# A delta-rule attention layer with experts: two level products merged, a narrower middle inverse level, one softplus, an even Q projection, new orders

## The diff under test

Seven things change together.

- Level 0 of part L has no product of its own. ScalarE copies the odd keys, undecayed, into a new slot of FL (`take_odd`), and the level 1 product moves 128 columns, both slots; the level 0 result is taken from it by ScalarE, the level 1 result by VectorE.
- The middle inverse level (5) keeps its operand packed, so that `x_(5)` loads 66 weight columns; `copy_x(5)` puts the result into place with two small copies.
- The softplus of the decay was Abs, Relu, Exp, 1+, Ln on ScalarE, one operation on VectorE and two on GpSimd; it is one Softplus activation.
- The Q projection wrote 4 and 512 columns into two banks; it writes 256 and 260.
- The top 2 of the router are found by rank and not by index.
- Two VectorE waits within the block inverse are put later.
- The lists of every engine have new orders, the first two and last three heads have lists of their own.

```diff
-        xh, xl = (sb(n, [P, HALVES, KT, TH], FR) for n in ("xh", "xl"))
+        xh, xl = (sb(n, [P, KT, HALVES * TH], FR) for n in ("xh", "xl"))
...
-        FL = sb("FL", [P, 2, 1, C, P])
+        FL = sb("FL", [P, 2, 2, C, P])
...
+        XM = sb("XM", [P, HALVES, C * HALF + WIDER])
...
+        q_ps = TH - QHALF + TAPS
...
+        def middle(s, at=0, n=C * HALF):
+            at += (s * HIGH + 1) * C * P
+            return NTK[:, at:at + n]
...
@@ ScalarE
             def take_first(h):
-                act.wait_ge(lvl_mm[L], lev(h, 0))
                 wait(act, low_out[L], 16 * h)
+                act.wait_ge(lvl_mm[L], lmm(h, 1, L))
                 _, right = pairs(NTlo[:, L], 1)
-                nc.scalar.copy(right, LV[L][:, 0:C * HALF].rearrange("p (b m n) -> p b m n", b=C, n=1)).then_inc(kk_done[L], 1)
+                nc.scalar.copy(right, quad(LV[L])[:, :, 0:HALF].unsqueeze(3)).then_inc(first_done, 1)
+            def take_odd(n):
+                act.wait_ge(silu_done, cv(n, CK))
+                wait(act, lvl_mm[L], lmm(n - 2, 1, L))
+                _, kept = pairs(FL[:, n % 2, ODD], 2)
+                odd = kd[:, L].rearrange("p b (m r two) -> p b m r two", r=2, two=2)[:, :, :, :, 1]
+                nc.scalar.copy(kept, odd).then_inc(odd_done, 1)
...
-                nc.scalar.activation(fsp[:, s, 1], A[0][:], ACT.Abs, bias=dtb[:, n:n + 1]).then_inc(f_abs, 1)
-                nc.scalar.activation(fsp[:, s, 0], A[0][:], ACT.Relu, bias=dtb[:, n:n + 1]).then_inc(f_relu, 1)
...
-                nc.scalar.activation(fsp[:, s, 1], fsp[:, s, 1], ACT.Exp, scale=-1.0).then_inc(f_exp, 1)
...
-                nc.scalar.activation(A[0][:], fsp[:, s, 1], ACT.Identity, bias=1.0).then_inc(f_w1, 1)
...
-                nc.scalar.activation(fsp[:, s, 2], fsp[:, s, 1], ACT.Ln, bias=1.0).then_inc(f_ln, 1)
+                nc.scalar.activation(fsp[:, s], A[0][:], ACT.Softplus, bias=dtb[:, n:n + 1]).then_inc(f_soft, 1)
...
-                if l < LEVELS - 1:
+                if l == LOW:
                     nc.scalar.copy(XL[:, s], narrow(TI[s])).then_inc(x_done[s], 1)
+                elif l < LEVELS - 1:
+                    n = 1 << l
+                    for m in range(HALF // n):
+                        at = (2 * m + 1) * n
+                        ins = nc.scalar.copy(XM[at:at + n, s, 0:C * HALF], TI[s][m * n:(m + 1) * n, 0:C * HALF])
+                    ins.then_inc(x_done[s], 1)
...
@@ TensorE
                 if x == CQ:
-                    with_x(qtail_ps, n, at, L, slice(TH - TAPS, TH))
+                    with_x(A[1][:, TH - QHALF:], n, at, slice(TH - TAPS, TH - TAPS + QHALF))
+                    with_x(A[2][:, 0:QHALF + TAPS], n, at, slice(TH - TAPS + QHALF, HALVES * TH)).then_inc(proj_done, 1)
...
                 if s == L:
-                    wait(pe, f_sub, half(n - 1, F))
+                    wait(pe, gate_done, n)
                     wait(pe, acc_done, 2 * (n - 3))
                 else:
-                    pe.wait_ge(f_relu, half(n, L))
+                    pe.wait_ge(f_soft, half(n, L))
                 with_xfg(n, WF, s).then_inc(f_proj, 1)
...
             def level(l, h, s):
                 n = 1 << l
-                x = 2 if s == F else 1
+                x = 2 if s == F or l == 1 else 1
...
-                right = decayed(h, s).rearrange("p x b (m two n) -> p x b m two n", two=2, n=n)[:, :, :, :, 1, :]
+                moving = FL[:, h % 2] if l == 1 and s == L else decayed(h, s)
+                right = moving.rearrange("p x b (m two n) -> p x b m two n", two=2, n=n)[:, :, :, :, 1, :]
                 rows = left_rows(l)
                 for b in range(C):
                     ins = mm(LV[s][0:rows, b * x * HALF:(b + 1) * x * HALF], KR[:, h % 2, s, b, 0:rows], right[:, :, b])
...
             def x_(l, h, s):
                 for b in range(C):
-                    if l < LEVELS - 1:
-                        ins = mm(narrow(TI[s])[:, b], NT[:, s, l - LOW, b], left[:, b])
+                    if l == LOW:
+                        ins = mm(narrow(TI[s])[:, b], NT[:, s, 0, b], left[:, b])
+                    elif l < LEVELS - 1:
+                        ins = mm(narrow(TI[s])[0:WIDE, b], middle(s, b * HALF, WIDE), left[:, b])
...
@@ TensorE's list, the start
-            for h in range(-1, H):
+            betas()
+            proj_f(0, L)
+            proj(0, CK)
+            proj_f(0, F)
+            proj(0, CV)
+            level(1, 0, L)
+            proj(0, CQ)
+            proj_g(0)
+            level(2, 0, L)
...
@@ and within its loop (p = h - 1, o = h - 2)
-                level(0, h, L)
...
                 level(1, h, L)
+                if h > 2:
+                    out_(h - 3, 1)
                 y_(o, 5)
                 proj(h, CQ)
+                level(2, h, L)
                 u_(o, 5)
+                proj_f(n, L)
                 turn_k(p, F)
-                proj_f(n, L)
+                x_(4, p, L)
                 s_(o, 5)
-                level(2, h, L)
+                x_(4, p, F)
                 y_(o, 6)
-                x_(4, p, L)
-                x_(4, p, F)
-                proj_f(n, F)
+                turn_qk(h, KL)
+                t_(4, p, L)
+                turn_qk(h, KF)
                 u_(o, 6)
```

More of the change, by code:

```diff
@@ L619, in _ @@
             w_rest(0)
-            for h in range(-1, H):
-                n, p = h + 1, h - 1
[L623 to L628, removed]
+            init(0, L)
+            level(0, 0, L)
+            w_rest(1)
+            level(1, 0, L)
+            pair_blocks(1, 0, L)
+            pair_blocks(2, 0, L)
+            level(2, 0, L)
@@ new lines, in _ @@
+            pair_blocks(3, 0, L)
+            init(0, F)
+            pair_blocks(4, 0, L)
+            pair_blocks(1, 0, F)
+            pair_blocks(5, 0, L)
+            level(0, 0, F)
+            columns(0)
+            level(1, 0, F)
+            pair_blocks(2, 0, F)
+            pair_blocks(3, 0, F)
+            level(2, 0, F)
+            pair_blocks(4, 0, F)
+            level(3, 0, L)
+            pair_blocks(5, 0, F)
+            pair_blocks(6, 0, L)
+            level(3, 0, F)
+            level(4, 0, L)
@@ new lines, in _ @@
+            level(4, 0, F)
+            level(5, 0, L)
+            w_rest(2)
+            level(5, 0, F)
+            init(1, L)
+            level(6, 0, L)
+            pair_blocks(1, 1, L)
+            level(0, 1, L)
+            pair_blocks(2, 1, L)
+            pair_blocks(6, 0, F)
+            level(1, 1, L)
+            level(6, 0, F)
+            init(1, F)
+            pair_blocks(1, 1, F)
+            pair_blocks(3, 1, L)
+            pair_blocks(4, 1, L)
+            level(0, 1, F)
+            level(2, 1, L)
@@ L658, in _ @@
-                pair_blocks(2, h, L)
+                level(2, h, L)
+                pair_blocks(3, h, L)
+                init(h, F)
+                pair_blocks(1, h, F)
+                pair_blocks(4, h, L)
+                level(0, h, F)
+            pair_blocks(2, H - 3, F)
+            columns(H - 3)
+            level(1, H - 3, F)
+            pair_blocks(5, H - 3, L)
+            level(2, H - 3, F)
+            pair_blocks(3, H - 3, F)
+            level(3, H - 3, L)
+            pair_blocks(4, H - 3, F)
@@ new lines, in _ @@
+            init(H - 2, F)
+            pair_blocks(3, H - 2, L)
+            pair_blocks(6, H - 3, F)
+            pair_blocks(1, H - 2, F)
+            level(0, H - 2, F)
+            pair_blocks(4, H - 2, L)
+            columns(H - 2)
+            level(1, H - 2, F)
+            level(2, H - 2, L)
+            level(2, H - 2, F)
+            pair_blocks(5, H - 2, L)
+            pair_blocks(2, H - 2, F)
+            level(3, H - 2, L)
+            pair_blocks(6, H - 2, L)
+            pair_blocks(3, H - 2, F)
@@ new lines, in _ @@
+            take_first(0)
+            silu(0, CV)
+            tap(0, CQ)
+            init_kr(0, F)
+            gate(0)
+            silu(0, CQ)
+            squares(0, KL)
+            squares(0, KF)
+            squares(0, QF)
+            f_s(1, L)
+            copy_nbt(0)
+            tap(1, CK)
+            f_s(1, F)
+            w_top(2)
+            f_d(1, L)
+            f_d(1, F)
+            raise_blocks(0)
+            silu(1, CK)
+            tap(1, CV)
+            init_kr(1, L)
@@ new lines, in _ @@
+            take_odd(1)
+            lower_t(0)
+            copy_krt(0, L)
+            gate(1)
+            silu(1, CV)
+            take_first(1)
+            init_kr(1, F)
+            tap(1, CQ)
+            copy_x(4, 0, L)
+            silu(1, CQ)
+            squares(1, KL)
+            copy_krt(0, F)
+            squares(1, KF)
+            copy_x(4, 0, F)
+            f_s(2, L)
+            squares(1, QF)
+            copy_x(5, 0, L)
+            for h in range(2, H - 2):
+                n, p, o = h + 1, h - 1, h - 2
+                if h > 2:
+                    copy_u(h - 3, 7)
+                if h > 2:
```

(265 more changed lines are left out.)

951 lines of the change are left out of this document (638 added, 313 removed).

## The computation

```python
q, k, v = (short_conv_silu(x @ w) for w in (q_w, k_w, v_w))          # 16 heads of 128, 4 taps
gk = -exp(A_log)[:, None] * softplus(x @ f_w1 @ f_w2 + dt_bias)
beta = sigmoid(x @ b_w)
q, k = l2norm(q) * Dk ** -0.5, l2norm(k)
def step(S, inp):                                                      # token by token, per head
    S = S * exp(g_t)[..., None]
    err = v_t - einsum('bhk,bhkv->bhv', k_t, S)
    S = S + b_t[..., None, None] * (k_t[..., None] * err[..., None, :])
    o_t = einsum('bhk,bhkv->bhv', q_t, S)
o = rmsnorm(o) * o_norm_w * sigmoid(x @ g_w1 @ g_w2 + g_b2)
x = layernorm(x + o @ o_w)
x = layernorm(x + routed_experts(x, top 2 of 16) + shared_expert(x))
```

## The kernel as it stood

| what | before |
|---|---|
| measured time, median of 3 (range) | 997.18 us (996.21 to 998.78) |
| profiled execution, span of the slowest core | 998.2 us |
| spans of the eight cores | 990.0 to 998.2 us |
| TensorE busy | 902.9 us, 90% |
| GpSimd busy | 695.7 us, 70% |
| VectorE busy | 686.3 us, 69% |
| ScalarE busy | 561.5 us, 56% |
| TensorE busy in 0 to 25, 25 to 55, 55 to 110 us | 11.88, 23.71, 42.83 us |
| granted TensorE clock in these three | 0.96, 0.69, 0.84 |
| TensorE waits from 110 to 795 us, largest two | 23.7 us for ScalarE's U, 9.0 us for VectorE's R |
| mean of the other two 512-column products of a projection (`xh,whl` and `xl,whh`) | 410 and 409 ns |
| chain that ended last | PE 74%, DVE 7%, issue 7%, ACT 4%, DMA 4%, POOL 3% |

### Profiler output for the unedited kernel

One profiled execution on the slowest core, in us unless ns is written; L12 is line 12 of the kernel. 1 busy time (PEld: TensorE's weight loads), 2 busy tenths in 40 slices (PEclk: granted clock), 3 DMA queues, 4 the chain that ended last, 5 costly groups with the idle time before them and its releaser, 6 DMA issues.

```text
span 998.2 us, 20296 instructions; the slowest of 8 cores (990.0 to 998.2 us)
## 1 busy us (share of the span) xinstructions
PE 902.9 (90%) x6816; PEld 820.8 (82%) x6816; DVE 686.3 (69%) x1579; ACT 561.5 (56%) x1239; POOL 695.7 (70%) x979
## 2 busy tenths in 40 slices
PE   4786989898989898989999999999999998987995
PEld 1666979897989898989898989898988987876884
DVE  4447675859595868586868586868685876334997
ACT  1755656657675767566667576757675651222331
POOL 4478786778787888787888788878887876121441
PEclk9787979899999999999999899999998999997998
DMA  4203030212121212112221222122212121510200
GB/s 112 64 12 78 17 82 12 56 30 56 44 57 43 55 46 56 44 52 49 52 48 52 49 52 49 52 49 52 49 52 49 31 49 31 181 48 1 79 17 21
DMA packets 112357, 50.48 MB, mean 51 GB/s; under 512 B 53248, under 2 KB 107648, under 8 KB 112256
## 3 DMA queue, kind: packets, MB, share of 16 engines
q1 hardware_dynamic: 112256, 49.20, 19.5%
HBM read 37.06 MB, written 12.12 MB: 49 GB/s over the span
## 4 chain that ended last, share of the span: by engine, by line
PE 74%; DVE 7%; issue 7%; ACT 4%; DMA 4%; POOL 3%; SPq 0%; POOLq 0%; DVEq 0%; ACTq 0%
PE a L1542 25%; PE ch L1542 11%; PE lvF L1542 11%; PE lvL L1542 8%; PE tiL L1542 7%; PE tiF L1542 7%; PE a L1628 2%; DMA scr_A<-NTK 1%; PE a L1649 1%; DMA blk<-scr_A 1%; DVE tiF L1191 1%; DMA R<-in_xT 1%; DVE tiF L1199 1%; DVE tiL L1203 1%; DVE bY L1194 1%
## 5 line engine op out<-in xcount | busy, mean ns | idle before, releaser
L603 POOL TENSOR_TENSOR NTK<-NTK,PB 128x256 f32<-128x256 f32 x192 | 125.9, 656 | 98.1 <-issue 85.9
L1040 DVE SCALAR_TENSOR_TENSOR pre<-a,const,pre 128x1023 f32<-128x1023 f32 (+1 forms) x144 | 157.8, 1096 | 21.8 <-ACT pre L740 21.0
L1542 PE MATMUL lvF<-FF,NTK 128*128 128x128 f32 (+3 forms) x896 | 129.0, 290 | 6.7 <-DVE AT L1105 2.9
L1542 PEld LDWEIGHTS lvF<-FF,NTK 128*128 128x128 f32 (+3 forms) x896 | 115.6, 187 | 10.8 <-issue 6.0
L1542 PE MATMUL lvL<-FL,NTK 128*128 128x64 f32 (+3 forms) x896 | 110.6, 269 | 6.7 <-ACT NTK L832 4.7
L877 ACT COPY U<-ch 128x128 f32<-128x128 f32 x128 | 34.2, 268 | 144.4 <-PE ch L1542 144.1
L1542 PEld LDWEIGHTS lvL<-FL,NTK 128*128 128x128 f32 (+3 forms) x896 | 105.8, 190 | 10.2 <-POOL FL L573 5.3
L606 POOL TENSOR_TENSOR FF<-FF,PB 128x512 f32<-128x512 f32 x96 | 107.8, 1123 | 0.0
L1542 PE MATMUL a<-xh,whh 128*128 128x512 f32 (+1 forms) x192 | 78.8, 410 | 1.7 <-DVE pre L1040 1.7
L1542 PE MATMUL ch<-U,KRt 128*128 128x128 f32 x224 | 53.6, 323 | 27.0 <-ACT U L877 27.0
L1542 PE MATMUL a<-xh,whl 128*128 128x512 f32 (+1 forms) x192 | 74.3, 387 | 0.0
(11 more groups left out here) (333 smaller groups left out, 2654.1 us busy)
## 6 DMA issues: line engine op xcount, KB each, us to landing
wh<-in_heads SPq DMA_DIRECT2D x16, 512.0 KB, 4.1
scr_A<-NTK SPq DMA_DIRECT2D x32, 256.0 KB, 2.3
TM<-scr_T SPq DMA_DIRECT2D x16, 512.0 KB, 4.2
TT<-scr_TT SPq DMA_DIRECT2D x16, 512.0 KB, 5.7
fsp<-in_experts SPq DMA_DIRECT2D x6, 384.0 KB, 3.6
ow<-in_o_w SPq DMA_DIRECT2D x16, 128.0 KB, 3.0
wh<-in_experts SPq DMA_DIRECT2D x3, 384.0 KB, 4.6
R<-in_xT SPq DMA_DIRECT2D x2, 512.0 KB, 7.8
```

The source lines that it names most:

```text
L603: nc.gpsimd.tensor_tensor(kl, kl, bcast(pl[:, :, 1:2], [P, C * HALF // n, n]), ALU.mult)
L1040: nc.vector.scalar_tensor_tensor(dst, src, w, dst, ALU.mult, ALU.add).then_inc(conv_done if back == HALO else conv_step, 1)
L1542: return nc.tensor.matmul(o, l, r, start=start, stop=stop)
```

## Forecast, written ahead of the run

The prediction took TensorE to bound the kernel: 997 us less 37 us of removed matmul work (2.31 us a head over 16 heads) and about 5 us at the start gives 955 us, range 938 to 973.

## On the chip

The edit saved 6.7% of the run time.

| what | before | after |
|---|---|---|
| time, median of 4 runs | 997.98 us (996.21 to 999.36) | 930.27 us (928.16 to 935.88) |
| spans of the eight cores, profiled execution | 990.0 to 998.2 us | 913.5 to 929.2 us |
| TensorE busy, idle of the slowest core | 902.9, 95.3 us | 848.0, 81.2 us |
| mean granted clock of that core | 0.942 | 0.965 |

The ratio is 0.933 (95% interval 0.9297 to 0.9363): 6.7% faster. The forecast was 955 us, 938 to 973; the right side, but the gain of 68 us is more than half as large again as the 42 us forecast.

What follows compares the result with a forecast made beforehand.

Steps and rivals of the forecast that it cites:

- That TensorE bounds the loop: Steady stretch: TensorE busy 57.5 of 60 us, no other engine past 49 us; shortening its work comes off almost whole.
- Which products shrink, and that the wider level 1 product costs nothing more: Per head: level 0 1.14 us, Q projection 0.75 us, middle level 0.42 us less; 128-column level 1 matmul 282 against 286 ns.
- That this work is worth 2.3 us a head, 37 us in all: TensorE's removed matmul work, priced by profile durations: 2.31 us a head, 37 us over 16 heads.
- That waits and orders are worth about 5 us: First 110 us, TensorE idle 32 us: betas and first F projection moved forward take off about 5 us.
- That the clock is 1.00 in a steady stretch: TensorE's granted clock in a steady stretch of 60 us taken as 1.00; lower clocks named only in the first 110 us.
- That the softplus would be a small gain and shorten the waits of the state chain: Loop: softplus worth little directly; should shorten waits for ScalarE's U (23.7 us) and VectorE's R (9.0 us).
- The passes counted: Softplus work leaving the loop: GpSimd's 41 us, VectorE's 22 us, most of five ScalarE passes and their table loads.
- the 41 us: GpSimd's softplus time that the prediction said the change takes out of the loop.
- two more and not three: New ScalarE work: three copies more per middle level, off the path if the order holds.
- The way to the slower side: New orders put products right behind copies they need: 2.5 us a head more waiting, about 1001 us; slower 0.04.

## Looking back

### Why the prediction was wrong

The main cause of the 68 us is the new lists of the engines, not the smaller products. With the new products, the softplus and the router, but with the old lists, the kernel takes 999.46 us against 998.8 us before: nothing is gained. With the new lists and all of TensorE's removed work put back it takes 955.0 us against 998.9 us: 44 us gained with no less to multiply. The removed work is then worth 24.8 us more (955.0 to 930.3). Under the old lists the same products bring 8.6 us (from 1008.1 us with the softplus alone to 999.5 us).

**That TensorE bounds the loop: right.** After the change it is busy 673.8 of 709.6 us of the loop, and no other engine over 533 us. Less work on it and less idle time both came off the whole time.

**Which products shrink, and that the wider level 1 product costs nothing more: right.** The level 0 product, the two unequal parts of the Q projection and the wide weights of the middle inverse level went as said; a 128-column level product takes 295 ns in the records after, a 64-column one 268, and in a full queue they start 113 and 105 ns apart.

**That this work is worth 2.3 us a head, 37 us in all: wrong size.** This term was mis-sized: it multiplied counts by the mean durations of the profile's groups. Those records overlap. In the timelines a 512-column matmul of the projection is 0.40 us long and the next starts after 0.23 us; the 4-column ones are 0.25 long and 0.11 apart, the 256-column ones 0.28 and 0.12, the 64-column ones 0.105 apart with 128 weight columns and 0.060 with 66 (eight in 0.48 us). By spacing, Q went from 2.14 us (303.29 to 305.43 us in the timeline before) to 1.52 us (276.66 to 278.18 after), level 0 gives 4 x 0.105 = 0.42 us and the middle level 8 x 0.045 = 0.36 us: 1.40 us a head. With the work put back a head took 48.76 us instead of 47.31, 1.45 us more, and the kernel 24.8 us more. The term was 37 us and measured 24.8. The Trainium skill, "TensorE: Matmul & The Clock Gate", section "Back-to-back issue gap", says that it is the spacing, set by weight load and matmul together, that matters for sustained throughput; the trace agrees (0.23 us apart against 0.40 long). The Trainium skill, same page, section "LDWEIGHTS (loading the stationary operand)" gives columns / 1.2 in ns, an estimate of 107 ns for 128 columns and 55 ns for 66; the spacings measured here are 105 and 60 ns.

**That waits and orders are worth about 5 us: wrong, and the main miss.** It was judged from the 32 us of idle time at the start and from two rows of waits, and all of it was put down to the start; the shorter waits of the state chain were named and stood in the sum with nothing. Measured, the new lists, together with the softplus, the router and the two moved VectorE waits, give 44 us with the work put back. In the loop, 759.0 us before against 731.4 us, TensorE idles 45.0 us (759.0 - 714.0) before and 30.2 us (731.4 - 701.2) with the new lists. The same matmuls also kept TensorE busy for less: 701.2 against 714.0 us. Over the whole span, as the mean of the eight cores, the 44 us are 21.3 us less idle time (95.8 to 74.5) and 23.0 us less busy time (898.2 to 875.2) for the same 6816 matmuls. TensorE's wait for U, which ScalarE copies in each step of the state chain, fell from 27.4 to 10.0 us and that for VectorE's R from 11.6 to 4.1 us in the changed kernel. The start gave 9.7 us and the part behind the last head's sums 9.9 us in the changed kernel against before, both more than the prediction had for all waits.

One thing the new lists do that can be counted: they put ScalarE's functions of one table together. The loads of its activation tables, 1283 ns each, fell from 83 (106.5 us) to 57 (73.1 us), three for each head and a few at the ends:

```profile
L924 ACT ACT_TABLE_LOAD x18 | 23.1, 1283 | 0.3
L896 ACT ACT_TABLE_LOAD x18 | 23.1, 1283 | 0.3
...
L915 ACT ACT_TABLE_LOAD x17 | 21.8, 1283 | 0.3
```

With the same softplus under the old lists there are 114 (146.3 us), and ScalarE has 11% or, with the new products, 15% of the chain that ended last; in the changed kernel it has 1%. How much of the 44 us this gives was not tried by itself.

**That the clock is 1.00 in a steady stretch: true of the one stretch looked at, and misleading.** The slowest core of the kernel before fell from 2.4 to 1.2 GHz for 3.4 or 6.8 us at 193.8, 296.2, 398.6, 449.8, 548.8, 651.2 and 750.2 us. Ahead of the fall at 296.2 us TensorE had waited 1.36 us for U, until 294.1 us, and it was waiting again, for R. The stretch around it, and one as thinly filled 50 us earlier without a fall:

```profile
240.00:250.00 10.00, 7.52 (x51) 6.47 (x49) 9.52 (x20) 7.94 (x13) 8.93 (x12) 1.00 0.13 15
290.00:300.00 10.00, 7.60 (x38) 6.15 (x37) 9.42 (x18) 7.55 (x12) 9.06 (x12) 0.81 0.14 16
```

So such waits alone do not tell which head gets a fall. The changed kernel's slowest core has one fall between 200 and 750 us, at 683.7 us. The mean over the cores in that stretch is 29.3 us at half clock before, 5.5 us after, 3.0 us with the work put back, and 38.6 us with the new products under the old lists. Over the whole span 111.4 us at half clock became 56.0 us. Where TensorE has work in its queue, half of such a stretch is lost: up to 28 us of the 68. That is an upper bound, as some of it lies in waits. The Trainium skill, same page, section "HAM oscillation — how this bites in real kernels", tells of a kernel whose waits for DMA between short bursts bring the clock down again and again; here the waits between 200 and 750 us are of up to 1.5 us on the slowest core, and a fall came once in one or two heads.

The clock was then tried from the other side: with ScalarE's copy of U held back by four spare copies twice in each head of the changed kernel, the wait for U rose from 10.0 to 31.5 us, the half-clock time from 200 to 750 us from 5.5 to 13.2 us (from 56.0 to 62.1 us over the whole span), and the kernel took 941.4 us, 11.2 us more. So added waits do bring the clock down in the loop, but these waits of 21.5 us cost about half of their sum, clock included; the rest was caught up. Of the 44 us, the 23.0 us of shorter busy time for the same matmuls lie close to the 27 us that half of the 54.3 us less at half clock would give (111.4 to 57.1 us with the work put back). That is an argument, not a test, as busy time also shrinks where matmuls follow each other more closely: about half of the 44 us is most likely the clock.

**That the softplus would be a small gain and shorten the waits of the state chain: wrong, taken by itself.** The kernel before with it (and the new router) takes 1008.1 us, 0.9% slower, and TensorE's wait for U stayed at 27.5 us. The passes counted were partly mis-sized: the single activation takes 78 us of busy time from GpSimd, whose second operation was left out of the 41 us, 19 from VectorE and 36 from ScalarE. ScalarE's table loads did not leave with the passes, as was forecast: under the old lists they rose from 83 to 114, 40 us more. The half-clock time from 200 to 750 us rose to 36.7 us, but over the whole span it is nearly the same (112.5 against 111.4 us), so the clock can explain 1 us of the loss at most; the added loads are the likely reason and were not tried alone. The buffer of the softplus went from 16 KB to 6 KB a partition. The middle level takes four small copies a head in the place of two, so two more and not three.

**The way to the slower side** that was named, new waits of 2.5 us a head from unfitting orders, is real, though the change does not have it. Moving five entries of TensorE's list in the kernel before gave 1036.3 us, with a new stop of 2.2 us a head ahead of the level 6 product, for VectorE's step on the level 5 result. Placing one copy on ScalarE ahead of the cast of the weights, under the old lists, cost 68 us (1067.4 against 999.5 us), with a wait of 3.2 us a head.

Left open, as no run has them: the new lists with the old softplus, the two moved VectorE waits alone, the order of ScalarE's functions alone, and the lists of loop, start and end each by itself.

### What to carry to other kernels

Price a matmul in a full queue by the distance from its start to the next start in the timeline, not by the mean duration of its group: here 0.23 against 0.40 us for 512 columns and 0.11 against 0.25 for 4. Look at the granted clock over every head and not in one stretch: here a stretch at 1.00 stood in a kernel with 111 us at half clock. In a kernel with hand-written lists for its engines, work that is taken out may give little until the lists are fitted again (the whole change gave 0 us with the old lists and 68 us with the new ones; the smaller products 8.6 and 24.8 us), and a list is hard to change alone: five entries moved in one list cost 37 us, one entry misplaced 68 us. Before an activation function is exchanged, count the table loads that it brings in the present order: here 83 became 114, and 57 only when the order changed too.

### What was not expected of the hardware

- Taking 133 us of busy time off the three other engines (the single softplus under the old lists) made the kernel 9 us slower. ScalarE's share of that, 36 us, already has 40 us of added table loads in it.
- The falls of the clock in the kernel before come at distances of two heads or one (193.8, 296.2, 398.6, 449.8, 548.8, 651.2, 750.2 us, with heads of 50.6 us), though the wait of 1.45 us for U up to 244.3 us was followed by none. With head times of 47.3 us and fewer waits they are nearly gone.
- Four spare 128x128 copies ahead of two of the eight steps of the chain, by their mean of 264 ns 2.1 us a head or 32 us in all, raised the time by 11.2 us.
